# Four of the seven layer-1 blocks in halves instead of three, a GpSimd add that waits for VectorE's rest, and two products moved behind a fold

### Which function is being tuned?

```python
def _L0_rec_ref(x0, k0, k1, k2):        # x0: (1024, 40, 16), k: (128, H, 40)
    x = x0
    outputs = []
    for k in (k0, k1, k2):
        x = jnp.einsum('bhd,bmd,ohm->bod', x, x0, k)
        outputs.append(jnp.sum(x, axis=-1))
    return jnp.concatenate(outputs, axis=1)
...
    e = jnp.stack([tbl_0[ids[:, 0]], tbl_1[ids[:, 1]], ..., tbl_39[ids[:, 39]]], axis=1)
    z = _L0_rec_ref(e, L0_rec_k0, L0_rec_k1, L0_rec_k2)
    h = jnp.concatenate([z, dense_ctx], axis=1)
    h = jnp.maximum(h @ W_top1 + b_top1, 0.0)
    h = jnp.maximum(h @ W_top2 + b_top2, 0.0)
    y = h @ W_top3
```

### Which lines change?

Block 0 joins blocks 2, 4 and 6: it is rounded by ScalarE at step 36, its rest is taken by VectorE at step 39 and it goes to PE as three products of halves in the next group (block 0 of the group after the next is multiplied at step 31, as before). GpSimd's third add of each chunk now waits until VectorE has taken one rest: that of block 2, 4, 6 and 0 in the four chunks of a group. VectorE's first two products of a group move from step 1 to step 3, behind the fold of step 1, and PE takes block 0 at step 3 instead of step 2. `prodH` and `prodL` still hold one block each.

```diff
@@ -55,15 +55,16 @@
 AHEAD_AT = 31
-PRODUCT_AT = [None, 1, 1, 11, 11, 21, 21]
-SPLIT = (2, 4, 6)
+PRODUCT_AT = [None, 3, 3, 11, 11, 21, 21]
+SPLIT = {0: (36, 39, 0), 2: (5, 9, 0), 4: (15, 19, 0), 6: (25, 29, 0)}
+ADD_BEHIND = {(0, 3): 2, (1, 3): 4, (2, 3): 6, (3, 3): 0}
+HALVES = 1
+BLOCK_AT = [3, 8, 13, 18, 23, 28, 33]
 EARLY = GROUPS
-ROUND_AT = [5, 15, 25]
-REST_AT = [9, 19, 29]
-BLOCK_AT = [2, 8, 13, 18, 23, 28, 33]
 X_HIGH, X_LOW, SUM_Z1 = 35, 37, 39
...
+        def splits(S, j):
+            return len(SPLIT) * (S - EARLY) + list(SPLIT).index(j) + 1
+        def used_before(S, j):
+            same = [i for i in SPLIT if SPLIT[i][2] == SPLIT[j][2]]
+            k = same.index(j)
+            return BLOCKS * S + same[k - 1] + 1 - (0 if k else BLOCKS)
...
-            def group(T, g, work, first):
+            def group(T, g, work, first, nxt, nxt2):
                 slots = CHUNKS * ADDS - first
                 spread = [0] * first + np.linspace(0, len(work), slots + 1).astype(int).tolist()
                 for c in range(CHUNKS):
                     K = T * TILE_CHUNKS + g * CHUNKS + c
                     total = acc[:, c % ACCS, :, :].rearrange("p a h -> p (a h)")
                     for i in range(1, ABANKS):
+                        if (c, i) in ADD_BEHIND:
+                            j = ADD_BEHIND[c, i]
+                            of = g + 1 if j else g + 2
+                            if (nxt if j else nxt2) and not is_early(T, of):
+                                To, go = group_at(T, of)
+                                pool.wait_ge(prod_rest, splits(To * GROUPS + go, j))
                         pool.wait_ge(act_done, ABANKS * K + i + 1)
...
+            def product_rest(T, g, j):
+                T, g = group_at(T, g)
+                S = T * GROUPS + g
+                room = SPLIT[j][2]
+                dve.wait_ge(prod_high, splits(S, j))
+                dve.tensor_tensor(prodL[:, room, :], prod[:, j, :], prodH[:, room, :].bitcast(f32),
                                   ALU.subtract).then_inc(prod_rest, 1)
...
-                        for k in range(len(SPLIT)):
-                            others.append((REST_AT[k], lambda k=k: product_rest(T, g + 1, k)))
+                        for j in SPLIT:
+                            if j:
+                                others.append((SPLIT[j][1], lambda j=j: product_rest(T, g + 1, j)))
                     others.append((X_LOW_LATE if late else X_LOW, lambda: x_low(T, g + 1)))
                     others.append((SUM_Z1_LATE if late else SUM_Z1, lambda: sum_z1(T, g + 1)))
                 if nxt2:
                     others.append((AHEAD_LATE if late else AHEAD_AT,
                                    lambda: product(T, g + 2, 0)))
+                    if not is_early(T, g + 2):
+                        others.append((SPLIT[0][1], lambda: product_rest(T, g + 2, 0)))
...
+            def round_product(T, g, j):
+                T, g = group_at(T, g)
+                S = T * GROUPS + g
+                act.wait_ge(prod_ready, BLOCKS * S + j + 1)
+                act.wait_ge(prod_used, used_before(S, j))
+                act.activation(prodH[:, SPLIT[j][2], :], prod[:, j, :], ACT.Copy
+                               ).then_inc(prod_high, 1)
...
-                            others.append((ROUND_AT[k], lambda k=k: round_product(T, g + 1, k)))
+                        for j in SPLIT:
+                            if j:
+                                others.append((SPLIT[j][0], lambda j=j: round_product(T, g + 1, j)))
+                if nxt2 and not is_early(T, g + 2):
+                    others.append((SPLIT[0][0], lambda: round_product(T, g + 2, 0)))
...
                 if j in SPLIT and not is_early(T, g):
-                    k = SPLIT.index(j)
+                    k, room = list(SPLIT).index(j), SPLIT[j][2]
                     if isinstance(T, int) and S == EARLY:
                         pe.wait_ge(wS_ready, 1)
-                    pe.wait_ge(prod_rest, len(SPLIT) * (S - EARLY) + k + 1)
-                    pe.matmul(pX1[:, :], wS[:, k, 0, :], prodH[:, :], start=False, stop=False)
-                    pe.matmul(pX1[:, :], wS[:, k, 1, :], prodH[:, :], start=False, stop=False)
-                    pe.matmul(pX1[:, :], wS[:, k, 0, :], prodL[:, :], start=False,
+                    pe.wait_ge(prod_rest, splits(S, j))
+                    pe.matmul(pX1[:, :], wS[:, k, 0, :], prodH[:, room, :], start=j == 0, stop=False)
+                    pe.matmul(pX1[:, :], wS[:, k, 1, :], prodH[:, room, :], start=False, stop=False)
+                    pe.matmul(pX1[:, :], wS[:, k, 0, :], prodL[:, room, :], start=False,
                               stop=j == BLOCKS - 1).then_inc(prod_used, 1)
                 else:
                     pe.matmul(pX1[:, :], w0[:, j, :], prod[:, j, :], start=j == 0,
```

More of the change, by code:

```diff
@@ L133, in build @@
         wS = sb("wS", [PR, len(SPLIT), 2, H], f32r, align=LINE)
-        prodH = sb("prodH", [PR, NG], f32r, align=LINE)
-        prodL = sb("prodL", [PR, NG], f32r, align=LINE)
+        prodH = sb("prodH", [PR, HALVES, NG], f32r, align=LINE)
+        prodL = sb("prodL", [PR, HALVES, NG], f32r, align=LINE)
         eT = sb("eT", [128, 2, CHUNKS, M])
@@ L442, in tile @@
                         n = FETCH_FIRST + sum(FETCHES[:g])
-                        group(T, g, ahead[n:n + FETCHES[g]], ADDS if g == 0 else 0)
+                        group(T, g, ahead[n:n + FETCHES[g]], ADDS if g == 0 else 0, True, True)
                     else:
-                        group(T, g, fetch(T, g + 3) if not last or g == 0 else [], 0)
+                        group(T, g, fetch(T, g + 3) if not last or g == 0 else [], 0,
+                              not last or g < GROUPS - 1, not last or g < GROUPS - 2)
             pool.wait_ge(idx_in, 32)
@@ L479, in product @@
                                   ALU.mult).then_inc(prod_ready, 1)
-            def product_rest(T, g, k):
+            def product_rest(T, g, j):
                 T, g = group_at(T, g)
                 S = T * GROUPS + g
-                dve.wait_ge(prod_high, len(SPLIT) * (S - EARLY) + k + 1)
-                dve.tensor_tensor(prodL[:, :], prod[:, SPLIT[k], :], prodH[:, :].bitcast(f32),
+                room = SPLIT[j][2]
+                dve.wait_ge(prod_high, splits(S, j))
+                dve.tensor_tensor(prodL[:, room, :], prod[:, j, :], prodH[:, room, :].bitcast(f32),
                                   ALU.subtract).then_inc(prod_rest, 1)
@@ L620, in x_high @@
                 act.activation(xH[:, g % 2, :], pX1[:, :], ACT.Copy).then_inc(xH_ready, 1)
-            def round_product(T, g, k):
+            def round_product(T, g, j):
                 T, g = group_at(T, g)
                 S = T * GROUPS + g
[L625 to L630, removed]
+                act.wait_ge(prod_ready, BLOCKS * S + j + 1)
+                act.wait_ge(prod_used, used_before(S, j))
+                act.activation(prodH[:, SPLIT[j][2], :], prod[:, j, :], ACT.Copy
+                               ).then_inc(prod_high, 1)
             def copy_G(K, T, t):
@@ L664, in activate, with group @@
                 a.then_inc(mlp_act, 1)
-            def group(T, g, nxt, zero, last):
+            def group(T, g, nxt, nxt2, zero, last):
                 def bank_work(s):
@@ L711, in tile @@
                 for g in range(GROUPS):
-                    group(T, g, not (last and g == GROUPS - 1), is_tile(T, 0), last)
+                    group(T, g, not (last and g == GROUPS - 1), not last or g < GROUPS - 2,
+                          is_tile(T, 0), last)
             copy_eT(0, 0)
```

### Where does the old version spend its time?

One profiled execution on the slowest core, in us unless ns is written; L12 is line 12 of the kernel. 1 busy time (PEld: TensorE's weight loads), 2 busy tenths in 40 slices (PEclk: granted clock), 3 DMA queues, 4 the chain that ended last, 5 costly groups with the idle time before them and its releaser, 6 DMA issues.

```text
span 1309.1 us, 25812 instructions
## 1 busy us (share of the span) xinstructions
PE 1269.3 (97%) x5632; PEld 991.0 (76%) x5632; DVE 1149.7 (88%) x3072; ACT 857.8 (66%) x2890; POOL 1026.0 (78%) x867
## 2 busy tenths in 40 slices
PE   1899999999999999999999999999999999999999
PEld 1577777777777777777777777777777777887787
DVE  3589899999999999999999999999999998787664
ACT  2466676676666767676776666766767766665562
POOL 7798888888888888888888888888888888653441
PEclk9899999999999999999999999999999999999999
DMA  6353222222222222222222222222222222220000
GB/s 180 94 189 80 68 69 72 64 65 58 63 48 67 72 68 62 64 62 47 61 69 71 64 63 57 55 54 68 72 64 64 57 64 47 65 55 17 3 3 1
DMA packets 136341, 84.07 MB, mean 64 GB/s; under 512 B 94176, under 2 KB 104672, under 8 KB 135969
## 3 DMA queue, kind: packets, MB, share of 16 engines
q1 hardware_dynamic: 125984, 80.28, 22.4%
q0 software_dynamic: 10240, 2.64, 2.7%
HBM read 76.31 MB, written 3.94 MB: 61 GB/s over the span
## 4 chain that ended last, share of the span: by engine, by line
PE 90%; DVE 4%; POOL 3%; issue 2%; ACT 0%; DMA 0%; SPq 0%; POOLq 0%; ACTq 0%
PE Y L876 21%; PE Y L878 21%; PE Y L877 21%; PE pX L760 8%; PE pG L772 5%; PE pP L784 5%; DVE acc L521 2%; POOL rows L397 2%; PE pX L755 1%; PE pX L756 1%; PE pX L757 1%; DVE prod L478 1%; PE pP L826 1%; PE pG L784 1%; PE pP L820 1%
## 5 line engine op out<-in xcount | busy, mean ns | idle before, releaser
L679 ACT ACTIVATE scaled<-Y,eT 128x128 f32<-128x128 f32 x2560 | 732.0, 371 | 399.4 <-PE Y L878 384.0
L521 DVE SCALAR_TENSOR_TENSOR acc<-Y,eT,acc 128x128 f32<-128x128 f32 x2560 | 698.7, 339 | 111.1 <-PE Y L878 95.5
L876 PE MATMUL Y<-k1H,xH 128*128 128x512 f32 x1280 | 596.2, 466 | 5.6 <-DVE acc L521 3.1
L429 POOL TENSOR_TENSOR acc<-acc,scaled 128x512 f32<-128x512 f32 x384 | 499.1, 1300 | 103.0 <-ACT scaled L679 93.9
L878 PE MATMUL Y<-k1H,xL 128*128 128x512 f32 x1280 | 502.8, 393 | 0.0
L877 PE MATMUL Y<-k1L,xH 128*128 128x512 f32 x1280 | 502.1, 392 | 0.0
L397 POOL DMA_INDIRECT rows<-in_table,idx x300 | 326.5, 1088 | 50.5 <-issue 26.1
L876 PEld LDWEIGHTS Y<-k1H,xH 128*128 128x128 f32 x1280 | 241.6, 189 | 84.7 <-DVE acc L521 22.8
L877 PEld LDWEIGHTS Y<-k1L,xH 128*128 128x128 f32 x1280 | 242.5, 189 | 72.5 <-issue 31.3
L878 PEld LDWEIGHTS Y<-k1H,xL 128*128 128x128 f32 x1280 | 240.6, 188 | 54.7
L425 POOL TENSOR_TENSOR acc<-scaled 128x512 f32<-128x512 f32 x128 | 169.4, 1324 | 96.8 <-ACT scaled L679 95.7
(11 more groups left out here) (81 smaller groups left out, 451.1 us busy)
## 6 DMA issues: line engine op xcount, KB each, us to landing
prod<-e SPq DMA_DIRECT2D x224, 240.0 KB
eRep<-e SPq DMA_DIRECT2D x32, 240.0 KB
rows<-in_table,idx POOLq DMA_INDIRECT x300
eBlk<-eT SPq DMA_DIRECT2D x256, 10.0 KB
e<-rows SPq DMA_DIRECT2D x192, 20.0 KB, 1.6
G<-in_k SPq DMA_DIRECT2D x1, 2560.0 KB, 12.3
mixed<-e SPq DMA_DIRECT2D x64, 40.0 KB
k<-in_k SPq DMA_DIRECT2D x1, 2560.0 KB, 10.6
```

The source lines that it names most:

```text
L429: pool.tensor_tensor(total, total, scaled[:, i, :], ALU.add).then_inc(add_done, 1)
L521: dve.scalar_tensor_tensor(total, Y[s % RING][:, q * H:(q + 1) * H], eT[:, g % 2, c, m:m + 1], total, ALU.mult, ALU.add).then_inc(stt_done, 1)
L679: o = act.activation(scaled[:, a, q * H:(q + 1) * H], Y[s % RING][:, q * H:(q + 1) * H], ACT.Copy, scale=eT[:, g % 2, c, m:m + 1])
L876: pe.matmul(y_, xH[:, half, x], k1H[:, w], start=True, stop=False)
```

### How fast was the old version?

| | |
|---|---|
| time, median of 3 runs | 1307.77 us (1307.11 to 1310.62) |
| the profiled execution: its own time, its span | 1311.0 us, 1309.1 us |
| granted TensorE clock of the core | 0.997 |
| busy share of the span | PE 97%, DVE 88%, ACT 66%, POOL 78% |
| the same from 650 to 800 us, of 150 us | PE 150.00, DVE 141.98, ACT 104.60, POOL 126.38 us |
| chain that ended last | PE 90%, DVE 4%, POOL 3%, issue 2% |
| DVE rest (L485), 84 times: shortest, median, longest | 678, 1318, 2417 ns |
| DVE product (L478), 224 times: shortest, median, longest | 668, 681, 1791 ns |
| DVE sum for z1 (L497), 32 times: shortest, median, longest | 677, 680, 684 ns |
| POOL add (L429), 384 times: shortest, median, longest | 1267, 1296, 1733 ns |
| PEld of L876 waiting for DVE folds (L521), 300 to 1150 us | 10.4 us in 43 waits, the longest 0.2 us |

### Did it help?

Change in run time: +12.7%.

The changed kernel takes 1474.16 us (median of 6 runs, 1472.76 to 1482.2) against 1309.42 us of the kernel before on the same chips: a ratio of 1.127, 95% interval 1.125 to 1.129. It is slower by 165 us; the prediction said 1330 us, range 1303 to 1346.

What follows compares the result with a forecast made beforehand. The prediction took PE, never idle in the steady stretch, to bound the kernel. Its saving of 4.8 us against +27 us of new waits gave about +22 us: 1330 us, range 1303 to 1346.

Steps and rivals of the forecast that it cites:

- PE alone bounds the kernel, so what PE saves comes off the end: Steady stretch: PE is never idle; its saving, 0.17 us a group, comes off the end if banks free in time.
- The gain predicted, 4.8 us: PE's block 0 in halves takes 0.69 us instead of 0.86: 0.17 us a group, for 28 groups -4.8 us.
- Rests of 0.68 us once GpSimd's add waits: On VectorE, a rest without GpSimd beside it should take about 0.68 us instead of 1.3 to 1.5.
- The chain from rest to third add, gather, fourth add and first fold: At a group's end, adds wait for block 0's rest, delaying the next group's first fold: PE waits about 0.7 us.
- 27 us for the chain and the delay behind it: Waits at the group's end and one chunk on: some 25 groups at about 1.1 us, +27 us.
- One chunk on, the two moved products cost another 0.3 to 0.9 us: One chunk after the group's end, moved products delay folds, next rest and adds: estimated 0.3 to 0.9 us more.
- Later chunks catch up: Chunks after those two places have no such pieces and catch up; no size was given.

### Why was the prediction wrong?

The main cause of the measured 165 us: the change makes VectorE's layer-1 products (two SBUF operands, 0.68 us when free) run beside GpSimd's adds, which hold them up. (SBUF is where the kernel keeps the tensors that these two work on, the PSUM banks aside.) A product went from 0.794 to 1.437 us on average, 144 us in all, VectorE fell behind, and PE waited 120 us for its folds. With the products replaced by an instruction that reads one SBUF tensor (it leaves the multiplication out, so the sums are of other numbers), everything else of the change kept, the kernel took 1329.24 us instead of 1474.16.

Step by step:

- **PE alone bounds the kernel, so what PE saves comes off the end.** Wrong as a rule here. PE was busy all of 650 to 800 us, but VectorE was busy for 141.98 of these 150 us as well. With block 0 in halves and nothing else of the change, PE has 0.17 us less to do in a group and the kernel still took 1313.48 us, 0.44% (0.30% to 0.59%) more than before. VectorE was 7 us busier there (1149.7 to 1156.9), and the weight loads of PE's banks waited 36.3 us for its folds instead of 22.8; that this is what ate the saving is read from these waits. The gain predicted, 4.8 us, did not show.
- **Rests of 0.68 us once GpSimd's add waits.** Right: 0.677 us on average, 669 to 684 ns.
- **The chain from rest to third add, gather, fourth add and first fold makes PE wait 0.7 us at step 6.** Right in place and size: a wait of 0.69 us there, with the fold starting 0.14 us after the fourth add ended, and 0.70 us with the one-operand instruction in place of the products. With that instruction, adding the waits cost 31 us (1297.83 to 1329.24), where the prediction had 27 us for the chain and the delay behind it. That these totals lie so close is partly luck: PE's waits for folds were 16.9 us there, and the rest of the 31 is not traced to the chain.
- **One chunk on, the two moved products cost another 0.3 to 0.9 us.** This is the step that failed: the term for the products was sized far too small. It took a product as 0.68 us "and more beside an add", 1.4 us for the moved pair, and had nothing for the pair behind it, at step 11. In the trace the moved pair takes 3.47 us and the next pair 4.29 us, and PE waits 1.58 us at step 8 and 2.59 us at step 16, 4.2 us in a group. The tail that tells of this stood in the profile before: a product took up to 1.791 us and a rest up to 2.417 us with a floor of 0.68. The prediction used it for the rests, which the change protects, and did not ask where the adds go that no longer run beside the rests.
- **Later chunks catch up.** Right in what PE shows: after the wait that ended at 703.13 us it has no other until the 0.69 us of the next group, which ended at 733.75 us. That the later chunks have no such pieces is not so: they have products at steps 21 and 31.
- **Where the adds go.** A third add waits for its rest 2.5 us on average, 4.3 us at most; the fourth add and the first of the next chunk then adjoin, about 3 us behind the rest, where VectorE has a fold, a sum and then its products. One product there took 3.68 us: it ended 0.56 us after the second of two adjoining adds, while its neighbour ran beside a gather in 0.68 us; all 23 products that took over 3 us had two adds beside them. In the kernel before with these waits alone, the rests gained 67 us and the products lost 86, and it took 1344.19 us.
- **Both parts do it, and more than add up.** On top of block 0 in halves (1313.48 us), the moved products alone cost 51 us (1364.08), the waits alone 68 us (1381.87), both 161 us. The surplus of 42 us comes with the slow clock, for which the prediction had no term: PE's waits for folds nearly add up (4.7 us with neither part, 48.3 and 66.8 us with one, 120.5 us with both), but its busy time was 1278.7 and 1278.3 us with one part and 1313.6 us with both. Behind a wait of 2.59 us its granted clock was 0.57 on average for 4 us (behind another of 2.58 us it stayed full), and over the whole run it was 0.979, against 0.997 with either part alone. With levels of full and half speed that is some 54 us more at the lower one, by this estimate 27 of the 42 us. It is read from these sums, not from a run of its own.

The Trainium skill bears on it: in "SBUF — State Buffer", section "Who interferes with whom", a VectorE instruction with two SBUF inputs contends with a GpSimd instruction that reads SBUF, and one with at most one SBUF input, outside the two-port modes, does not. The traces agree on both: 3.69 us at most for a product of two SBUF tensors beside adds, 0.694 us at most for the one-operand instruction in its place. The page's section "SBUF: two separate sides" says that the one that starts first holds the shared pair of ports for its whole instruction. The measurement differs: one product, which the trace has starting at 697.75, before the add of 698.37, was held until after the next add, and no run here explains it.

What stays open: what products placed beside gathers only would do; it was not tried. That this alone, with the waits kept, would bring the change below the time before is not to be expected: with the one-operand instruction no product was held up at all, and the kernel with the waits still took 1329.24 us, 20 us more than before; without them it took 1297.83.

### What carries over to other kernels?

When a wait protects one instruction from a collision, follow the engine that waits: its work is not gone, it comes later and closer together, so look at what it meets there. Here it met instructions of the same kind as the protected ones, in larger number (7 products a group against 3 or 4 rests). A wide gap between the shortest and the longest time of one instruction form, 0.67 and 1.79 us here, is the sign that its place in time has a price, and a plan that moves either side has to be costed at the tail. And with two engines near full, a saving on the first is only worth what the second has to spare.

### What did the runs show of the hardware that was not expected?

- In the changed kernel's trace every VectorE product of two SBUF tensors that took over 1 us had a GpSimd add beside it. A product beside GpSimd's adds ended 0.54 to 0.56 us after the add (735.34 + 1.75 = 737.09 against 734.94 + 1.61 = 736.55; 701.43 against 700.87), and it got no turn between two adjoining adds: 3.68 us for one product. An add can pay as well, but less: the one at 734.94 took 1.61 us instead of 1.30, those beside the product of 3.68 us did not.
- A gather issued by GpSimd does not hold a product up: 0.68 us for the one at 701.36, beside a gather from 701.03 to 702.26, and 748 ns at most for the 70 products of that trace that met gathers and no add.
- After a PE wait of 2.59 us products follow each other at 0.42 to 0.45 us instead of 0.23 until 706.6 us, some 3.5 us; one group earlier, behind a wait of 2.58 us, they stayed 0.23 apart.
